# A graph layer on one core: layer-norm scaling moved to ScalarE, a shorter edge search, and GpSimd's two branches swapped

**Profiler page.** The page is one execution under the profiler, slowest core; times in us unless marked ns, Lnnn a source line. Parts: engine busy times, 40 slices in busy tenths (PEclk is TensorE's granted clock), DMA queues, the critical chain, the costliest instruction groups (busy, mean ns, idle before and its releaser), DMA issues.

```text
span 2317.5 us, 53451 instructions
## 1 busy us (share of the span) xinstructions
PE 1972.2 (85%) x18208; PEld 1618.1 (70%) x18208; DVE 1270.1 (55%) x4454; ACT 683.7 (29%) x1713; POOL 1696.0 (73%) x1765
## 2 busy tenths in 40 slices
PE   0268888888888889999998999998999899899897
PEld 0146666666666767787787787787787787787786
DVE  6864654554555556455455455455455545545554
ACT  1332322232222223233233233233333333333322
POOL 3477777777777777777777777777777777777772
PEclk9979999998999999999999999999999999999999
DMA  7454544444444444444444444444444444444442
GB/s 214 174 163 134 150 133 129 144 136 132 134 140 137 136 138 129 124 136 122 127 135 123 126 136 123 126 133 124 127 132 126 127 128 129 126 129 129 126 124 47
DMA packets 157154, 307.40 MB, mean 133 GB/s; under 512 B 37298, under 2 KB 100251, under 8 KB 156622
## 3 DMA queue, kind: packets, MB, share of 16 engines
q0 software_dynamic: 81680, 225.69, 34.3%
q1 hardware_dynamic: 73725, 78.47, 10.4%
q10 hardware_dynamic: 1508, 0.02, 0.0%
HBM read 272.10 MB, written 31.96 MB: 131 GB/s over the span
## 4 chain that ended last, share of the span: by engine, by line
PE 49%; POOL 23%; issue 10%; DVE 8%; DMA 7%; ACT 2%; POOLq 0%; DVEq 0%; SPq 0%; ACTq 0%
POOL ring L549 22%; PE bank L1418 13%; PE bank L1399 12%; PE bank L1421 6%; DMA ring<-table,idx_now 6%; PE bank L1413 4%; PE bank L1537 2%; PE bank L1441 2%; DVE hot L1042 2%; PE bank L1516 1%; PE bank L1532 1%; DVE s_lo L1061 1%; PE bank L1562 1%; DVE ring L844 1%; PE bank L1410 1%
## 5 line engine op out<-in xcount | busy, mean ns | idle before, releaser
L549 POOL DMA_INDIRECT ring<-table,idx_now x1691 | 1649.4, 975 | 508.6 <-issue 467.1
L1399 PE MATMUL bank<-hot,ring 128*128 128x256 f16 (+10 forms) x9408 | 783.7, 236 | 165.8 <-DMA ring<-table,idx_now 126.4
L1399 PEld LDWEIGHTS bank<-hot,ring 128*128 128x128 f16 x9408 | 673.5, 99 | 244.9 <-DVE hot L1042 81.9
L1042 DVE TENSOR_SCALAR hot<-iota,key_now,hot_v 128x272 f16<-128x272 f16 (+8 forms) x1723 | 511.9, 351 | 20.1 <-PE bank L1399 3.5
L1418 PE MATMUL bank<-wr,s_hi 128*128 128x256 f16 x3136 | 374.0, 279 | 0.0
L1418 PEld LDWEIGHTS bank<-wr,s_hi 128*128 128x128 f16 x3136 | 316.2, 101 | 60.3 <-issue 11.9
L697 ACT ACTIVATE s_hi<-bank 128x512 f16<-128x512 f32 x392 | 212.0, 593 | 273.8 <-PE bank L1399 270.4
L1061 DVE SCALAR_TENSOR_TENSOR s_lo<-s_hi,bank 128x512 f16<-128x512 f16 x392 | 250.8, 681 | 41.7 <-ACT s_hi L697 36.6
L1421 PE MATMUL bank<-wr,s_lo 128*128 128x256 f16 x1568 | 187.2, 273 | 0.0
L1070 DVE SCALAR_TENSOR_TENSOR u_g<-bank,x_g 128x256 f32<-128x256 f32 x49 | 20.7, 423 | 300.6 <-PE bank L1421 294.1
L1421 PEld LDWEIGHTS bank<-wr,s_lo 128*128 128x128 f16 x1568 | 153.4, 98 | 17.8
(11 more groups left out here) (242 smaller groups left out, 2009.1 us busy)
## 6 DMA issues: line engine op xcount, KB each, us to landing
ring<-table,idx_now POOLq DMA_INDIRECT x1691
work<-table SPq DMA_DIRECT2D x49, 128.0 KB
xnt_d<-work SPq DMA_DIRECT2D x49, 128.0 KB
xnt_g<-xnt_d SPq DMA_DIRECT2D x49, 128.0 KB
q2nt_d<-work SPq DMA_DIRECT2D x49, 128.0 KB, 1.9
work<-q2nt_d SPq DMA_DIRECT2D x49, 128.0 KB
x_g<-x SPq DMA_DIRECT2D x48, 128.0 KB
u_d<-u_g SPq DMA_DIRECT2D x48, 128.0 KB
```

What stands on the lines that cost most here:

```text
L549: pool.indirect_dma_start(ring[:, b, :], None, own, bass.IndirectOffsetOnAxis(ap=idx_now[:, parity, b:b + 1], axis=0), oob_is_err=False)\
L1042: dve.tensor_scalar(hot[:, b % OH, 0:w], iota16[:, lo * R:hi * R], key_now[:, b:b + 1], hot_v[:, b % BLOCKS:b % BLOCKS + 1], ALU.is_equal, ...
L1399: last = mm(banks[2 * (q % 2) + h][:, (l - q * BANK_N) * R:(r - q * BANK_N) * R], ring[:, b, part * D + h * P:part * D + (h + 1) * P], hot ...
```

**Timings so far.**

| | us |
|---|---|
| median of 3 runs | 2315.38 |
| lowest and highest run | 2310.55, 2315.47 |
| the profiled execution, its own time | 2319.09 |
| its span, first to last instruction | 2317.5 |
| GpSimd busy (share of the span) | 1696.0 (73%) |
| TensorE busy | 1972.2 (85%) |
| VectorE, ScalarE busy | 1270.1 (55%), 683.7 (29%) |

**Task.**

```python
xn  = (x - mean(x)) / sqrt(var(x) + 1e-5)             # per row of 256
agg = segment_sum((xn @ W_rel[r])[src, type], dst)    # 206250 edges, 16 relations
x   = x + relu(agg + xn @ W_self + bias) + mix(xn)    # mix: a normalised linear attention
x   = x + ffn(layernorm(x))                           # shared MLP and 2 of 4 experts
```

**Modification.**

1. ScalarE does the seven scalings of a chunk: VectorE only makes the reciprocal and a bias (minus mean times reciprocal, 128x7), and ScalarE applies scale and bias as activations in place, ahead of its copy to f16.
2. In the search the cast of the fetched rows goes; the count reads the integers.
3. The order check moves back behind chunk 4's statistics and chunk 3's bias, and the window bounds stand ahead of it. The zeroing of the last chunk's buffer goes from VectorE to GpSimd, behind its work on chunk 2.
4. The seven small loads (first edges of rows, tails) go from SyncE's queue to ScalarE's, as its first instructions.
5. GpSimd's branch with the table's gathers stands ahead of the general branch.

```diff
+    nbias = sb("nbias", [P, 2, CH])
@@ sync: between ln_in(1) and ln_in(2)
-            with nc.allow_non_contiguous_dma(reason="the first edge of each row"):
-                sp.dma_start(heads[0:ROWS - 1, :], ...).then_inc(s["next_in"], 16)
-            for k, (own, full) in enumerate(((dst_g, dst), (src_g, src), (typ_g, etype))):
-                sp.dma_start(own[HALVES - 1:HALVES, 0:ENDING], ...).then_inc(s["tail_in"], 16)
-                sp.dma_start(own[HALVES - 1:HALVES, ENDING:HALF], ...).then_inc(s["tail_in"], 16)
@@ gpsimd: ln_pool
             for c in range(1, NC_P):
                 ln_pool(c)
+                if c == LAST_X:
+                    pool.wait_ge(s["lo_ready"], c + 1)
+                    pool.memset(xc[c][96:P, :, :], 0.0).then_inc(s["pad_made"], 1)
+                    pool.wait_ge(s["pad_made"], 1)
@@ gpsimd: branches
             general = pool.value_load(flag[0:1, 0:1])
+            with pool.If(general < 1):
+                gather_all(table)
             with pool.If(general > 0):
...
                 gather_all(sums_t)
-            with pool.If(general < 1):
-                gather_all(table)
@@ scalar: first instructions
+            (the seven loads, as act.dma_start)
             act.wait_ge(s["idx_ready"], 6)
@@ scalar: ln_hi
             def ln_hi(c):
+                own = xc[c % XBUFS]
+                act.wait_ge(s["ln_scaled"], c + 1)
+                for j in range(CH):
+                    ins = act.activation(own[:, j, :], own[:, j, :], ACT.Identity, bias=nbias[:, c % 2, j:j + 1],
+                                         scale=rstd[:, c % 2, j:j + 1])
+                ins.then_inc(s["xn_ready"], 1)
                 act.wait_ge(s["xn_ready"], c + 1)
@@ vector: ln_scale
                 dve.wait_ge(s["dve_p"], ln_links["n"])
-                for j in range(CH):
-                    ins = dve.tensor_scalar(own[:, j, :], own[:, j, :], mv[:, c % 2, j, 0:1],
-                                            rstd[:, c % 2, j:j + 1], ALU.subtract, ALU.mult)
-                ins.then_inc(s["xn_ready"], 1)
+                dve.scalar_tensor_tensor(nbias[:, c % 2, :], mv[:, c % 2, :, 0], -1.0, rstd[:, c % 2, :], ALU.mult,
+                                         ALU.mult).then_inc(s["ln_scaled"], 1)
@@ vector: search
-            link(dve.tensor_copy(row_f, row_f.bitcast(I32)))
-            link(dve.tensor_scalar(row_f, row_f, anchor, None, ALU.is_lt, ALU.add,
+            link(dve.tensor_scalar(row_f, row_f.bitcast(I32), anchor, None, ALU.is_lt, ALU.add,
                                    accum_out=ec[hv, 5:6]))
@@ vector: order of the rest
   before: stats(2) scale(1) | order check | stats(3) scale(2) | window bounds | wait, zero buffer | stats(4) scale(3) | span checks
   after:  stats(2) scale(1) | stats(3) scale(2) | window bounds | stats(4) scale(3) | order check | span checks
```

More of the change, by code:

```diff
@@ L263, in build @@
         names = """search_in consts_in x_in0 x_in1 x_in2 x_in3 weights_in mixing_in bias_in rel_in0 rel_in1 pad_made edges_pad
-            rows_in next_in tail_in order_done ln_done sd_ready xn_ready hi_ready lo_ready tab_out0 tab_out1 tab_out2 tab_out3 rf_ready rf_wide
+            rows_in next_in tail_in order_done ln_done ln_scaled sd_ready xn_ready hi_ready lo_ready tab_out0 tab_out1 tab_out2 tab_out3 rf_ready rf_wide
             row_ready row_got start_ready spans_ready places_made edges_got edges_kf srcf_ready turned turned_k turned_s prep_dve
@@ L326, in _ @@
             ln_in(1)
-            with nc.allow_non_contiguous_dma(reason="the first edge of each row"):
-                sp.dma_start(heads[0:ROWS - 1, :], dst.rearrange("(r c) -> r c", c=ROW)[1:ROWS, 0:1])\
-                  .then_inc(s["next_in"], 16)
-            for k, (own, full) in enumerate(((dst_g, dst), (src_g, src), (typ_g, etype))):
[L331 to L334, removed]
             ln_in(2)
@@ L620, in _ @@
                 gather_all(sums_t)
-            with pool.If(general < 1):
-                gather_all(table)
         @block.scalar
         def _(act):
+            with nc.allow_non_contiguous_dma(reason="the first edge of each row"):
+                act.dma_start(heads[0:ROWS - 1, :], dst.rearrange("(r c) -> r c", c=ROW)[1:ROWS, 0:1])\
+                  .then_inc(s["next_in"], 16)
+            for k, (own, full) in enumerate(((dst_g, dst), (src_g, src), (typ_g, etype))):
+                act.dma_start(own[HALVES - 1:HALVES, 0:ENDING], full[E - ENDING:E].rearrange("(a c) -> a c", a=1))\
+                  .then_inc(s["tail_in"], 16)
+                act.dma_start(own[HALVES - 1:HALVES, ENDING:HALF], c_pad[k:k + 1, 0:HALF - ENDING])\
+                  .then_inc(s["tail_in"], 16)
             act.wait_ge(s["idx_ready"], 6)
@@ L838, in ln_scale @@
             def ln_scale(c):
-                own = xc[c % XBUFS]
                 dve.wait_ge(s["sd_ready"], c + 2)
@@ L882, in _ @@
             ln_scale(1)
[L885 to L891, removed]
             ln_stats(3)
@@ L902, in _ @@
                 link(dve.scalar_tensor_tensor(win[hv, j, BWD:FWD], is_bwd, none, fwd[:, BWD:FWD], ALU.mult, ALU.add))
-            dve.wait_ge(s["lo_ready"], LAST_X + 1)
-            dve.memset(xc[LAST_X][96:P, :, :], 0.0).then_inc(s["pad_made"], 1)
             ln_stats(4)
             ln_scale(3)
+            dve.wait_ge(s["next_in"], 16)
+            link(dve.memset(steps[:, ROW - 1:ROW], 0.0))
+            link(dve.tensor_tensor(steps[:, 0:ROW - 1], rows[:, 1:ROW], rows[:, 0:ROW - 1], ALU.subtract))
+            link(dve.tensor_tensor(steps[0:ROWS - 1, ROW - 1:ROW], heads[0:ROWS - 1, :],
+                                   rows[0:ROWS - 1, ROW - 1:ROW], ALU.subtract))
+            link(dve.tensor_reduce(ec[0:ROWS, 0:1], steps, AX.X, ALU.min))
+            dve.tensor_scalar(bad[0:ROWS, 0:1], ec[0:ROWS, 0:1], 0.0, None, ALU.is_lt).then_inc(s["order_done"], 1)
             link(dve.memset(half_c[hv, 4:5], FAR))
```

**Forecast.** GpSimd's unstalled gathers bound the kernel, so the first gather sets the end. Prologue 15.8 and branch 5.6 us make 21.4 less, 2294.0 us; own range 2291 to 2297, 8 in 10 for 2287 to 2303.

**After the run.** The changed kernel takes 2290.26 us, the median of 4 runs (2286.03 to 2293.68), beside 2313.54 for the kernel before on the same chip (4 runs, 2310.55 to 2315.47). The ratio is 0.99 with a 95% interval of 0.9877 to 0.9922: 23.3 us less. The profiled execution took 2288.70, with a span of 2287.1.

The account below looks back on a forecast made before the run.

Parts of the forecast that it names:

- The frame: Whole kernel: GpSimd gathers without a stall, so the end is first gather plus 2168.6 us plus 42.0 us of drain.
- The branch: GpSimd before the first gather: placing the gathers behind the first test takes off 5.6 us of jump.
- The prologue: Everything up to the last store of the table: brings the first gather 15.8 us earlier.
- Scaling on ScalarE: Prologue, each chunk: seven activations take 3.0 to 3.6 us on ScalarE, 3.6 taken.
- The lock: Prologue: VectorE instructions with two inputs, the new bias one too, wait for GpSimd's running subtraction; otherwise first gather 1.3 us earlier.
- Search: Prologue, VectorE: without the 3.84 us cast and with rows landing at 19.5, the search ends at 22.1, not 29.35.
- the count at 19 to 20: Sign that the forecast is right: VectorE's count in the search stands at 19 to 20 us.
- The five bias loads: ScalarE's queue before chunk 3: five small loads take 1.7 us beyond its copy.
- VectorE is late here: Prologue before chunk 5's statistics: span checks fall into chunk 3's subtraction, end at 52.9, and ScalarE waits 10 us.
- Branch or weights: Rival at the first gathers: the branch gives nothing or late weights lose its 5.6 us; 2299.6 us, chance 0.14.
- ScalarE eats it: Rival in the prologue: scalings cost twice as much, ScalarE holds the chain; no change, 2311 or more, chance 0.04.
- The loop fetches its code: Rival in the gather loop: its back branch stalls fetching code, 135 us at the full 5.62; 2429 us, chance 0.05.

Follow-up runs that it names:

- Branches alone: Kernel before with only GpSimd's branches swapped, the table's gathers ahead of the general branch: 2307.65 us, ratio 0.998 to the kernel before.
- scaling alone: Kernel before with only the seven scalings of a chunk moved to ScalarE: 2303.12 us, ratio 0.9962 to the kernel before.
- old branch order: Changed kernel with GpSimd's general branch again ahead of the table's gathers: 2294.97 us, ratio 0.9931 to the kernel before.
- short jump: Changed kernel with GpSimd's branches in the old order and the general branch cut to one small instruction: 2289.43 us, ratio 0.9905 to the kernel before.
- three moves together: Changed kernel with bias loads and cast of the sources behind ScalarE's last chunk, edge-list fetches behind the zeroing: 2284.98 us, ratio 0.988 to the kernel before.

**Why the prediction was right, and which of its steps was not.**

**The frame held.** End = first gather + stream + drain: over the kernels of the table the first gather ranges from 82.0 to 106.9, while the stream stays at 2153.7 to 2168.6 and the drain at 42 to 50. Two profiles of one kernel differ by 8.6 in the stream, so a gain of a few us there could hide, and the medians have to say. Branches alone, scaling alone, old branch order and short jump were run side by side: their first gathers came 5.5, 9.1, 17.7 and 22.5 us earlier, and their medians fell by 4.8, 9.4, 17.5 and 23.1. For the change itself it is 22.8 and 23.3. The later runs follow less closely: on one chip four medians fell 3 to 5 us more than their first gathers, on another one fell 1.9 less, and why is not shown. The prediction's sign of 2168 us from first to last gather was a number of one execution and did not come again.

**The branch** was priced at 5.6 us: 5.5 alone (106.89 to 101.38), 5.1 in the changed kernel (89.19 to 84.07), and 4.8 of it in the median of the run that has nothing else. Entering it costs 0.10, as the sum had it.

**The prologue** was priced at 15.8 and gave 17.7 (106.89 to 89.19). Step by step, ends in us:

| step | predicted | measured |
|---|---|---|
| rows of the search land | 19.5 | 21.2 |
| search ends | 22.1 | 23.9 |
| chunk 0 copied by ScalarE | 23.6 | 23.8 |
| chunk 1's bias freed by GpSimd's first subtraction | 27.5 | 27.5 |
| chunk 1 leaves ScalarE, GpSimd | 33.0, 36.7 | 32.8, 36.5 |
| chunk 2's subtraction, zeroing | 43.2, 45 | 42.9, 44.6 |
| chunk 3 copied by ScalarE | 46.3 | 52.0 |
| span checks end | 52.9 | 48.5 |
| chunk 5's load lands | not in the sum | 52.3 |
| chunk 5's statistics end | 56.0 | 55.4 |
| chunk 6's load lands | not in the sum | 57.9 |
| chunks 4, 5, 6 leave ScalarE | 62.0, 67.8, 75.3 | 61.3, 66.8, 74.0 |
| last subtraction, store, first gather | 79.0, 83.8, 85.5 | 77.7, 82.4, 84.1 |

- **Scaling on ScalarE.** 3.6 us for seven, from the pointer's 0.092 and an overlap of 0.1: 3.55. The Trainium skill (ScalarE: Activation LUTs, "What ACT_TABLE_LOAD costs") gives 186 ns + 0.833 ns an element, 93 ns for each pointer, and 93 ns of overlap between neighbours; the estimate from it is 7 x 0.492 + 0.093 = 3.54 us, and the trace agrees.
- **The lock.** The smallest instructions with two inputs wait for a running subtraction: 128x7 elements for 3.22 us, one column for 3.41, 49x1 for 2.72 (the first two in the changed kernel, the third with the bias loads late). Where VectorE's long one came first, GpSimd's subtraction took 5.50 or 4.68 instead of 3.57. The prediction's choice to let the new bias instruction wait was right. The rule of the Trainium skill (SBUF — State Buffer, "Who interferes with whom") agrees with these rows on both sides.
- **Search.** The rows landed 1.7 us later than said, so the sign "the count at 19 to 20" did not come (21.25), and the search ended 1.8 later. It cost nothing, because chunk 1's bias, ready for its turn at 27.15, met the lock until 27.5 anyway. With the small loads back on SyncE the search ends at 27.7 and the first gather moves by 2.0 us; so their move is worth that at the first gather, and 3.5 was too much.
- **The five bias loads.** Priced at 1.7 us, they held ScalarE 8.35: the one load's 7.95 is the largest error of a term. The run without that hold has the same first gather, so it is hidden.
- **The step that failed is "VectorE is late here".** The prediction let the span checks set chunk 5's statistics, at 52.9. In the changed kernel they were done at 48.5, because ScalarE's hold had put off the subtraction that they were to meet, and the load of chunk 5 set it, at 52.3: 0.92 MB that took 15.86 us, because the three edge lists were fetched at the same time. No term of the sum was a load of chunk 5 or 6. The 52.9 and the 52.3 lie 0.6 us apart, and that is luck. The sum came out because another limit stood where the predicted one would have been. Both limits are shown: with the edge lists away the load lands at 42.8 and the checks, done at 48.8, are what is waited for; with ScalarE's hold away the checks end at 51.3 and the load is waited for.
- **The rest** is small: of the 1.4 us by which the first gather came earlier than said, 0.6 are there at chunk 5's statistics, another 0.4 up to the end of chunk 5, which took ScalarE 5.5 us and not 5.8, and 0.3 more at the cast and chunk 6.

**The rivals.** "Branch or weights" falls by the run with the branches alone. The weights do stand on the chain of the first group now, up to GpSimd's next piece at 183.1, but GpSimd waits no longer than 0.3 us for TensorE. "ScalarE eats it" had s = 1.09 as its border; s is 0.507. "The loop fetches its code" had 0.89 us a pass; the branch takes 53 ns.

What the runs don't separate is the rest of the prologue's 17.7 us: the scaling alone gives 9.1 and the small loads, taken back, cost 2.0; the cast, the order check and the zeroing, which by subtraction share the other 6.6, were not tried each by itself.

**What to carry to other kernels.**

Where one engine streams without a stall, price a change of what stands ahead of it at that engine's first instruction, and let the medians say whether it arrives; a difference of 11 us between two profiles of the stream was no gain at all. In such a prologue, list every limit of each chunk, the landing of its load among them with what shares the DMA engines, and not only the engine that looks crowded. Here the loads of two chunks set the pace, and VectorE's checks were done 3.8 us before the first of them landed; taking away ScalarE's hold alone, or the edge lists alone, brought the first gather no earlier, and only three moves together gave some 2 us. And a branch that is nearly always taken belongs where the sequencer reaches it without a far jump.

**What the runs showed of the hardware that was not expected.**

- A jump over GpSimd's long branch cost 5.62 to 5.70 us, with one packet of instructions moved in the gap and the DMA engines full (share 1.07 and 1.08); a jump over one instruction cost 0.13, with none.
- A small DMA issue on ScalarE's queue held its sequencer for 7.95 us while the DMA engines were full (share 1.01), for 6.74 with the small loads back on SyncE, and for 0.99 with the edge lists away; the seven small loads at the start of the same queue took 0.27 to 0.53 each, where one of them had held SyncE for 6.36.
- A chunk of 0.92 MB took 6.3 us to land without the edge lists (DMA share 0.82 in its stretch) and 15.86 beside the fetch of all three (1.01).
- The stream of 1691 gathers varies by up to 15 us from one kernel's profile to another's (2153.7 to 2168.6), by 4.7 and 8.6 between two of the same kernel.
